# One loop for a quantised FFN and the queries of the next attention, with keys loaded per head

### What is the reference?

```python
x = x + tanh(g_xattn[0]) * wkv(time_decay, time_first, layernorm(x), ctx_2048)       # scan over 256 steps
h = gelu(bitlinear(layernorm(x), w1))                                                # 512 -> 2048
x = x + tanh(g_ffn[0]) * bitlinear(h, w2)                                            # 2048 -> 512
q = fq(layernorm(x) @ Wq + bq); k, v = fq(ctx_2048 @ Wkv + bkv)                      # 16 heads of 32
x = x + tanh(g_xattn[1]) * (fq(softmax(q @ k.T)) @ v @ Wp + bp)                      # 2048 queries x 2048 keys
x = x + tanh(g_ffn[1]) * ternary_ffn(layernorm(x))                                   # 512 -> 1408 twice -> 512
```

### What was edited?

The FFN and the queries become one block, `bit_ffn_and_queries`, with one loop of 24 steps: a step works on up to eight tiles at different places of the pipeline, and a tile's queries are formed when its FFN result is there. The mean and variance of a row come tile by tile, with GpSimd taking the root. The inner layer's PSUM tile is three banks of 512 columns, and GELU takes 512 columns at a time. The keys are no longer loaded in the queries' block: SBUF gets them at the start of the attention, one load of 0.5 MB per head, queued ahead of `wp`, and the scores wait for them in five groups of heads. In the mixer ScalarE copies the keys out of PSUM into one of two buffers, ScalarE in place of GpSimd makes the second of three bf16 pieces of the keys, the key stages stand elsewhere in the order, and the ring `W` has two places in place of three; the bias rows are made in the first block.

In the diff the lines that the two old functions lose are left out, but for the loads of the keys.

```diff
-    WR, NR, VR = 3, 4, 4
+    WR, NR, VR = 2, 4, 4
...
-        KF, KI, KR = t.sb("KF", [P, D]), t.sb("KI", [P, D]), t.sb("KR", [P, D])
+        KF, KI, KR = t.sb("KF", [P, 2, D]), t.sb("KI", [P, D]), t.sb("KR", [P, D])
...
-                    pool.wait_ge(kr1, m + 1)
-                    nc.gpsimd.tensor_copy(KP[:, m % 2, :, 1, :], by_head(KR[:])).then_inc(kp1, 1)
...
-                        act.wait_ge(vmax, n)
-                    nc.scalar.activation(VA[:], pV[:], ACT.Abs).then_inc(vabs, 1)
+                    if n >= 2:
+                        act.wait_ge(vmax, n - 1)
+                    nc.scalar.activation(VA[:, n % 2, :], pV[:], ACT.Abs).then_inc(vabs, 1)
+                if unit(s + 1):
+                    scale_turned(s + 1)
+                if unit(s - 1):
+                    act.wait_ge(k_summed, n + 1)
+                    if n >= 2:
+                        act.wait_ge(kf32, n - 1)
+                    nc.scalar.copy(KF[:, n % 2, :], pK[:]).then_inc(k_kept, 1)
...
+                if unit(s - 2):
+                    act.wait_ge(kr1, m + 1)
+                    nc.scalar.copy(KP[:, m % 2, :, 1, :], by_head(KR[:])).then_inc(kp1, 1)
...
+                    if s:
+                        pe.wait_ge(k_kept, s)
+                    product_of(pK, 0, lambda c: C[:, b % 2, c, half * P:(half + 1) * P], 0).then_inc(k_summed, 1)
...
-                    dve.wait_ge(k_summed, m + 1)
-                    nc.vector.tensor_reduce(ks[:, 0, :], by_head(pK[:]), AX.X, ALU.max,
+                    dve.wait_ge(k_kept, m + 1)
+                    nc.vector.tensor_reduce(ks[:, 0, :], by_head(KF[:, m % 2, :]), AX.X, ALU.max,
...
+def bit_ffn_and_queries(nc, g, w12, w3, Wq, bq, bp, v_scratch, q_scratch, x_scratch, up_scratch, down_scratch):
...
+            def hidden(m):
+                for w in range(HID0 // D):
+                    k = 4 * m + w
+                    if w == 0:
+                        pe.wait_ge(xt, m + 1)
+                    if k >= PH:
+                        pe.wait_ge(gelu_done, k - PH + 1)
+                    for c in range(DC):
+                        ins = nc.tensor.matmul(pH[:, k % PH, :], XT[:, m % 2, c, :], W1[:, c, D * w:D * w + D],
+                                               start=(c == 0), stop=(c == DC - 1))
                     ins.then_inc(h_summed, 1)
...
+            def query(m):
+                pe.wait_ge(xct, m + 1)
+                if m:
+                    pe.wait_ge(qf, m)
+                else:
+                    pe.wait_ge(wq_in, 16)
+                    pe.wait_ge(winv_step, 3)
+                for c in range(DC):
+                    ins = nc.tensor.matmul(pQ[:], XCT[:, m % 2, c, :], wq[:, c, :], start=(c == 0), stop=(c == DC - 1))
+                ins.then_inc(q_summed, 1)
...
+                if tile(n - 1):
+                    hidden(n - 1)
+                if tile(n - PRODUCT):
+                    query(n - PRODUCT)
+                if tile(n - 2):
+                    turn_hidden(n - 2, 0)
+                if tile(n):
+                    turn_rows(n)
+                if tile(n - 4):
+                    output(n - 4)
+                if tile(n - 2):
+                    turn_hidden(n - 2, 1)
+                if tile(n - TURN):
+                    turn_centered(n - TURN)
+                if tile(n - FINISH):
+                    turn_query(n - FINISH)
...
+            def round_slice(k):
+                i = k % TERNS
+                at = SLICES + k
+                whole = raw[:, at % RAWS, :]
+                act.wait_ge(raw_in[at % RAWS], at // RAWS * 16 + 16)
+                nc.scalar.activation(whole, whole, ACT.Copy, bias=ROUND, scale=winv[:, k:k + 1]).then_inc(wshifted, 1)
+                act.wait_ge(wshifted, k + 1)
+                if k >= TERNS:
+                    act.wait_ge(tern_out[i], k // TERNS * 16)
...
+            def gelu(m):
+                for w in range(HID0 // D):
+                    k = 4 * m + w
+                    act.wait_ge(h_summed, k + 1)
+                    if w == 0 and m >= 2:
                         act.wait_ge(hq, m - 1)
+                    nc.scalar.activation(H[:, m % 2, D * w:D * w + D], pH[:, k % PH, :], ACT.Gelu,
...
+            for n in steps:
+                if tile(n - 1):
+                    gelu(n - 1)
+                m = n - 2
+                if tile(m):
                     act.wait_ge(hshift, m + 1)
+                    if m >= 2:
+                        act.wait_ge(h_turned, 2 * m - 2)
+                    nc.scalar.activation(HQ[:, m % 2, :], H[:, m % 2, :], ACT.Copy, bias=-ROUND).then_inc(hq, 1)
+                    keep_turned_hidden(m, 0)
+                if tile(n):
                     act.wait_ge(x_turned, n + 1)
+                    if n >= 2:
+                        act.wait_ge(h_summed, 4 * n - 4)
+                    nc.scalar.copy(XT[:, n % 2], pXT).then_inc(xt, 1)
+                if n == 1:
+                    act.wait_ge(v_spread, 1)
+                    nc.scalar.copy(VINV[:], pQ[:]).then_inc(vinv_ready, 1)
+                value = n - VALUE - 1
+                if tile(value):
+                    act.wait_ge(vscaled, value + 1)
+                    nc.scalar.activation(V[:, value % VR, :], V[:, value % VR, :], ACT.Copy, bias=ROUND).then_inc(vshifted, 1)
+                if n < SIZED_BY:
+                    for k in range(3 * n, 3 * n + 3):
+                        size(k)
+                if n == ROUND_AT:
+                    act.wait_ge(winv_ready, 1)
+                if ROUND_AT <= n < ROUND_AT + SLICES:
+                    round_slice(n - ROUND_AT)
+                if tile(value):
+                    act.wait_ge(vshifted, value + 1)
+                    nc.scalar.activation(g.VI[:, value, :], V[:, value % VR, :], ACT.Copy, bias=-ROUND).then_inc(vi, 1)
+                if tile(m):
+                    keep_turned_hidden(m, 1)
+                m = n - TURN
+                if tile(m):
+                    act.wait_ge(xc_turned, m + 1)
+                    if m >= 2:
+                        act.wait_ge(q_summed, m - 1)
+                    nc.scalar.copy(XCT[:, m % 2], pXC[:]).then_inc(xct, 1)
+                m = n - FINISH
+                if tile(m):
+                    act.wait_ge(q_turned, m + 1)
+                    if m >= GRP:
+                        act.wait_ge(q_out[m % GRP], m // GRP * 48)
+                    nc.scalar.copy(QT[:, m % GRP], pQT).then_inc(qt, 1)
...
+            for n in steps:
+                i, q, late = n % 2, n - FINISH, n - CENTER
+                if tile(n):
+                    if n >= 2:
+                        dve.wait_ge(xq, n - 1)
+                    nc.vector.tensor_scalar(XN[:, i, :], g.X[:, n, :], g.rstd[:, n:n + 1], g.shift[:, n:n + 1],
                                             ALU.mult, ALU.add).then_inc(xn, 1)
+                if tile(q):
+                    dve.wait_ge(q_summed, q + 1)
+                    if q == 0:
                         dve.wait_ge(bq_in, 16)
+                    else:
+                        dve.wait_ge(qround, q)
+                    nc.vector.tensor_tensor(QF[:], pQ[:], bias[:], ALU.add).then_inc(qf, 1)
+                if tile(n):
+                    dve.wait_ge(xn, n + 1)
+                    if n >= 4:
+                        dve.wait_ge(gelu_done, 4 * (n - 3))
+                    nc.vector.tensor_reduce(small[:, n % GRP, 0, 0:1], XN[:, i, :], AX.X, ALU.max,
+                                            apply_absolute_value=True).then_inc(xmax, 1)
+                if tile(q):
+                    dve.wait_ge(qf, q + 1)
                     nc.vector.tensor_reduce(qs[:, 0, :], by_head(QF[:]), AX.X, ALU.max,
                                             apply_absolute_value=True).then_inc(qmax, 1)
+                if tile(n):
+                    back = row_factors(n, 0, xmax, xstep, xinv, g.wmean[:, 0:1])
+                    nc.vector.tensor_scalar(XN[:, i, :], XN[:, i, :], back, ROUND, ALU.mult, ALU.add).then_inc(xshift, 1)
+                if tile(q):
+                    dve.wait_ge(qmax, q + 1)
                     nc.vector.tensor_scalar(qs[:, 3, :], qs[:, 0, :], QSCALE / 127, 1e-8, ALU.mult, ALU.max)
+                    nc.vector.tensor_scalar(g.NQS[:, q, :], qs[:, 0, :], -QSCALE / 127, -1e-8, ALU.mult,
+                                            ALU.min).then_inc(qunit, 1)
+                if tile(n):
+                    dve.wait_ge(xshift, n + 1)
+                    if n >= 2:
+                        dve.wait_ge(x_turned, n - 1)
+                    nc.vector.tensor_scalar(XQ[:, i, :], XN[:, i, :], -ROUND, None, ALU.add).then_inc(xq, 1)
+                if n == 0:
+                    value_steps()
+                if tile(q):
+                    dve.wait_ge(qunit, q + 1)
                     nc.vector.reciprocal(qs[:, 1, :], qs[:, 3, :]).then_inc(qinv, 1)
+                if tile(late):
+                    dve.wait_ge(centered, late + 1)
+                    if late >= 2:
```

(207 more changed lines are left out.)

560 lines of the change are left out of this document (153 added, 407 removed).

### Where does the old version spend its time?

The page is one execution under the profiler, slowest core; times in us unless marked ns, Lnnn a source line. Parts: engine busy times, 40 slices in busy tenths (PEclk is TensorE's granted clock), DMA queues, the critical chain, the costliest instruction groups (busy, mean ns, idle before and its releaser), DMA issues.

```text
span 1586.4 us, 24369 instructions
## 1 busy us (share of the span) xinstructions
PE 1199.7 (76%) x8240; PEld 573.4 (36%) x8240; DVE 1256.3 (79%) x2125; ACT 969.9 (61%) x1067; POOL 829.7 (52%) x791
## 2 busy tenths in 40 slices
PE   2767774789967636877877787888888788788796
PEld 1334332345433311333333443344334344333342
DVE  4978897578765428999999999989999989998121
ACT  4647673777726626666766667666777766767120
POOL 4535552000050006777777778766777866877420
PEclk9988897799978865577766999998999999999899
DMA  7545453410078643655555555566555666655432
GB/s 293 191 145 147 133 146 100 154 39 1 1 285 261 232 149 125 188 171 178 168 169 171 181 173 183 171 202 218 187 180 186 196 205 194 194 188 163 132 94 87
DMA packets 281626, 260.96 MB, mean 165 GB/s; under 512 B 58785, under 2 KB 225697, under 8 KB 278690
## 3 DMA queue, kind: packets, MB, share of 16 engines
q1 hardware_dynamic: 269538, 255.13, 50.6%
q10 hardware_dynamic: 11968, 4.33, 1.0%
HBM read 162.80 MB, written 96.60 MB: 164 GB/s over the span
## 4 chain that ended last, share of the span: by engine, by line
POOL 36%; issue 16%; PE 6%; DVE 3%; ACT 1%; DMA 0%; POOLq 0%; SPq 0%; DVEq 0%; ACTq 0%
POOL at_ET L1607 27%; POOL at_nbias L1598 4%; PE at_pG L1471 3%; PE at_pG L1454 2%; POOL at_HT L1648 2%; DVE at_SS L1511 2%; POOL at_ON L1616 1%; DVE at_EW L1520 1%; DVE X L1557 0%; POOL at_rstd L1636 0%; POOL at_OT L1656 0%; ACT at_E L1698 0%; POOL at_wp L1592 0%; POOL X L1625 0%; DMA at_wp<-in_Wp 0%
## 5 line engine op out<-in xcount | busy, mean ns | idle before, releaser
L1698 ACT ACTIVATE at_E<-at_SS,at_nbias 128x2048 uint8<-128x2048 f32 x256 | 512.6, 2002 | 264.7 <-POOL at_nbias L1598 264.1
L1511 DVE TENSOR_SCALAR_CACHE_REDUCE at_SS<-at_pS,NQS 128x1024 f32<-128x1024 f32 x512 | 634.5, 1268 | 49.5 <-PE at_pS L1382 48.4
L1607 POOL CAST at_ET<-at_EP 128x2048 f16<-128x2048 uint8 x256 | 484.0, 1891 | 13.5 <-DMA at_EP<-e_scratch 0.3
L1382 PE MATMUL at_pS<-KT,at_QT 128*128 128x512 bf16 x1024 | 367.2, 446 | 115.4 <-DVE at_SS L1511 92.7
L1395 PEld LDWEIGHTS at_pO<-VI,at_ET 128*128 128x128 f16 x4096 | 169.7, 100 | 268.2 <-POOL at_ET L1607 158.5
L1395 PE MATMUL at_pO<-VI,at_ET 128*128 128x32 f16 x4096 | 184.4, 181 | 75.6 <-POOL at_ET L1607 54.8
L1454 PE MATMUL at_pG<-X 128*128 128x512 f16 x704 | 200.7, 386 | 1.9 <-DVE X L1548 1.9
L1520 DVE STREAM_TRANSPOSE at_EW<-at_E 128x512 uint32<-128x512 uint32 x256 | 181.2, 708 | 8.5 <-ACT at_E L1698 8.5
L1598 POOL TENSOR_SCALAR at_nbias<-at_low 128x1 f32<-128x1 f32 x256 | 74.1, 289 | 207.9 <-DVE at_SS L1511 198.1
L1382 PEld LDWEIGHTS at_pS<-KT,at_QT 128*128 128x128 bf16 x1024 | 71.6, 101 | 203.0 <-DVE at_SS L1511 133.1
L1471 PE MATMUL at_pG<-X,at_HT 128*128 128x512 f16 x352 | 96.3, 407 | 12.8 <-DVE X L1557 8.4
(11 more groups left out here) (218 smaller groups left out, 1677.5 us busy)
## 6 DMA issues: line engine op xcount, KB each, us to landing
e_scratch<-at_EW SPq DMA_DIRECT2D x256, 256.0 KB, 2.1
at_EP<-e_scratch SPq DMA_DIRECT2D x256, 256.0 KB, 3.0
mx_raw<-in_w SPq DMA_DIRECT2D x16, 1024.0 KB, 6.5
X<-up_scratch SPq DMA_DIRECT2D x44, 256.0 KB, 3.2
X<-down_scratch SPq DMA_DIRECT2D x88, 128.0 KB, 2.8
f_raw<-in_w SPq DMA_DIRECT2D x12, 704.0 KB, 4.4
qr_raw<-in_w SPq DMA_DIRECT2D x12, 704.0 KB, 11.1
kt_scratch<-mx_KTS SPq DMA_DIRECT2D x16, 512.0 KB, 4.3
```

Source lines behind the costliest of these rows:

```text
L1382: ins = nc.tensor.matmul(pS[:, half, 512 * w:512 * w + 512], QT[:, i, :], g.KT[:, head_of(u), lo:lo + 512], start=True, stop=True)
L1511: nc.vector.tensor_scalar(SS[:, u % RING, half * HALF:(half + 1) * HALF], pS[:, half, :], g.NQS[:, q, h:h + 1], None, ALU.mult, ALU.min, a ...
L1607: nc.gpsimd.tensor_copy(ET[:, r].rearrange("p g k (a j) -> p g k a j", a=4), EP[:, r].bitcast(U8).rearrange("p (a g j k) -> p g k a j", a= ...
L1698: nc.scalar.activation(E[:, u % 2, :], SS[:, u % RING, :], ACT.Exp, bias=nbias[:, h:h + 1], scale=-1.0, accum_out=total[:, q % 2, h:h + 1] ...
```

### How fast was the old version?

| | before |
|---|---|
| time, median of 3 runs | 1582.47 us (1578.49 to 1587.32) |
| the profiled execution: its time, its span | 1588.54 us, 1586.4 us |
| PE (TensorE matmul) busy | 1199.7 us, 76% of the span |
| DVE (VectorE) busy | 1256.3 us, 79% |
| ACT (ScalarE) busy | 969.9 us, 61% |
| POOL (GpSimd) busy | 829.7 us, 52% |
| mean DMA rate over the span | 165 GB/s |

### What was expected?

PE was taken to bound the merged loop of FFN and queries. From 1582 us, 38 (loop) and 8 (mixer) were taken off and 23 (attention's start) added: 1559 us, between 1530 and 1590.

### What happened to the run time?

Run time went up by 0.75%.

The kernel got slower: 1597.33 us (median of 13 runs, 1588.19 to 1602.79) against 1584.56 us before (median of 13). The ratio is 1.0075, with a 95% interval of 1.0056 to 1.0093: a small loss, but clear of the noise.

What follows compares the result with a forecast made beforehand.

Steps and rivals of the forecast that it cites:

- PE sets the pace: FFN and queries: in one loop the queries' chain hides behind the FFN's matmuls; about 280 us for 325, likely 38 gained.
- The prediction's slower side: Merged loop in lock step, each step awaiting ScalarE's last copy, nothing gained; late wp makes it 1598 us; slower 0.16.
- The mixer: Mixer: PE's 32 us wait for VectorE to release the keys in PSUM goes; 8 us gained.
- the forecast's lower bound: Whole kernel: the lower end of the predicted range, 1530 us.
- nearly full: Mixer: VectorE has little room left, and ScalarE gets two more copies per unit, so only 8 us gained.
- The stretch taken for the FFN and the queries: From the mixer's last GpSimd work at 263 us to the attention's first instruction at 588 us: 325 us.
- The start of the attention: Attention: keys and queries queued ahead of wp take 30 us; first bias near 37 us, 23 us lost.

### Why was the prediction wrong?

It forecast 1559 us and a faster kernel; the kernel took 1597.33 us and got slower by 0.75%.

- **The main cause: in the merged loop TensorE and ScalarE wait for each other in every step.** ScalarE copies each transposed inner tile from PSUM into one of two buffers. The change moved the output matmuls that still read this buffer behind the transposes and the queries' matmuls of the same step; the kernel before, with the same two buffers, had them ahead of the transposes, and its copy waited for the transposes alone. After the change ScalarE stood idle for 83 us ahead of that copy, everything else of its step came after it, and TensorE stood idle for 42 us until the next GELU and for 19 us until ScalarE's copies were done (the lock). A step in which ScalarE also rounds weights took 17 to 20 us. With the output matmuls put earlier in TensorE's order, and nothing else changed, such a step took 13.45 us, the loop 260.5 us in place of 332.8 and the kernel 1520.71 us: 76.6 us less, and 4% less than the kernel before. A third buffer in place of the new order gave 1531.82 us.
- **The step that failed:** "PE sets the pace", with about 280 us for the FFN and the queries in one loop. The loop took 332.8 us, and the two blocks before it 314.7. The estimate of the work was not what failed: with the lock undone by either way the loop took 260.5 and 271.6 us. It counted the work of the engines, and a wait of ScalarE's small enough to fit in; it did not follow which of TensorE's instructions frees the buffer for each of ScalarE's. No row of the kernel before could show the lock, as the old order does not have it. It could be read by setting the wait of ScalarE's copy in the kernel before (the output of two tiles back) beside TensorE's new order of calls in the diff.
- The prediction's slower side, the loop in lock step at 18 us a step with nothing gained there, and 1598 us in all, had a chance of 0.16. It is near in kind, with another reason: it had each step wait for ScalarE's last copy, where it is the first copy of the step that is held, with all others behind it. That its total came within 1 us is luck: it had the loop break even and the mixer gain 8 us, where the loop lost 18 us and the mixer gained 32.8.
- **The mixer was mis-sized:** 8 us gained were forecast, 32.8 us came. So either remedy for the lock alone brought the kernel to about the forecast's lower bound of 1530 us (1531.82) or below it (1520.71). VectorE was taken to be nearly full, but it idled for 20.6 us behind the keys' product; after the change it idled for 4.4 us there. Undoing ScalarE's copy of the keys alone gave back 13.2 us of the 32.8. Another 5.5 us lie ahead of the first scan, which began at 31.77 us in place of 37.30: GpSimd makes the bias rows in the first block now, and VectorE waited there for GpSimd for 6.0 us in place of 14.9. The rest, some 14 us, belongs to the mixer's other edits together and stays open among them. The stretch taken for the FFN and the queries also held some 10 us of the mixer and the change of blocks: the mark chosen, GpSimd's last work at 263 us, is not the block's end, and the next block began at 273 us.
- **The start of the attention came out as forecast:** 23 us lost were predicted, by 30 us for 9.8 MB ahead of the scaling of `wp`; 22.7 us were lost (the first bias 36.3 us after the start, against 13.6). With the load of `wp` put ahead of the keys the kernel took 1577.43 us, 20 us less.
- In the profiled executions the sum of the stages, -32.8 + 18.0 + 22.7 = +7.9 us, is the first bias at 609.58 us in place of 601.62. Behind it the attention kept its pace.

### What carries over to other kernels?

When two pipelines are merged into one loop, write down for each buffer which instruction frees it and where that stands in the step: an engine that takes its instructions in order turns one late buffer into a delay of everything behind it, and if the first engine waits for that in turn, the step grows beyond the work of either (17.9 us here, with 13.1 us of TensorE's and 11.3 us of ScalarE's). The Trainium skill's page "Perfetto Trace Analysis" (section Optimization Strategy) takes a gap that repeats all through a stretch as a sign that there may be too few buffers; here the trace agrees (a third buffer took 65 us away), but the same two buffers in the order of the kernel before did better (76.6 us less), so look at the order first. And when a load that was hidden in one block is moved to the head of the next, look at what it is queued ahead of, and put what the first result needs in front (20 us here).

### What did the runs show of the hardware beside this?

**The lock cost TensorE's clock too.** In the rounding steps (length, busy us with instructions of PE, PEld, DVE, ACT and POOL, granted clock, DMA share, GB/s) the changed kernel (ten steps), and then the one with the third buffer (nine steps):

```profile
346.50:525.60 179.10, 131.10 (x660) 64.60 (x658) 99.80 (x222) 112.83 (x136) 24.36 (x40) 0.93 0.31 94
```

```profile
334.60:455.20 120.60, 109.75 (x605) 56.43 (x603) 93.65 (x210) 103.87 (x126) 22.02 (x36) 1.00 0.43 131
```

With idle times of 3.46 and 1.25 us in a step the granted clock was 0.93, a mean over time at its two levels of 1.2 and 2.4 GHz; with one idle time of 1.1 us in a step, 1.00. The queries' matmuls, which stand right behind the longer idle time, took 4.48 us a tile in the first stretch (44.75 us for ten) and 3.60 in the second (32.37 us for nine). Over the whole loop the same 1102 matmuls were busy for 229.6 us with the lock, 213.7 us with the third buffer and 211.2 us with the output matmuls earlier, so faster matmuls are 16 of the 61 us that the loop gained with the third buffer, and 18 of the 72 us with the new order. The same loop code in the profiled run with `wp` ahead of the keys had 0.90 in these steps; its waits were as long (86.6 and 41.8 us), its matmuls were busy for 235.7 us, and the loop took 340.4 us (241.8 to 582.3) in place of 332.8. The Trainium skill's page "TensorE: Matmul & The Clock Gate" (section What's actually happening) says that the slow level is the default and that activity lifts it; the two stretches agree with that.

**VectorE's short instructions grew while GpSimd worked.** In the mixer of the kernel before, the same instruction twice on VectorE, and GpSimd at these times:

```profile
148.94 1.50 DVE L626 TENSOR_SCALAR mx_KF<-mx_KF 128x512 f32<-128x512 f32 x1
...
165.73 0.42 DVE L626 TENSOR_SCALAR mx_KF<-mx_KF 128x512 f32<-128x512 f32 x1
```

```profile
147.19 2.96 POOL L366 TENSOR_TENSOR mx_W<-mx_W,mx_C 128x512 f32<-128x512 f32 x2 [11.41 <-ACT mx_W L431]
...
163.18 1.48 POOL L385 TENSOR_TENSOR mx_KP<-mx_KR,mx_KP 128x512 bf16<-128x512 f32 x1
```

The first ends just behind GpSimd's instruction (150.44, GpSimd's at 150.15), the second starts after GpSimd is done (164.66). The median of this instruction was 1374 ns in the kernel before and 414 ns in the one after, where GpSimd has one cast less per unit and the order is another. The cast is not the reason: with ScalarE's copy of the keys alone undone, and GpSimd still without the cast, the median was 1376 ns. The Trainium skill's page "SBUF — State Buffer" (section Who interferes with whom) states that VectorE, in its two-port modes, and GpSimd lock each other out of a shared port for a whole instruction; these rows fit that. How much of the mixer's gain comes from it was not measured apart; in sum VectorE's 275 instructions from the first scan to the mixer's end were busy for 201.92 us before and 195.55 us after, only 6.4 us less, as others grew (a scan from 830 to 942 ns in the mean).
